# Semaphores cleared inside the next layer, the first layer's bridge and one expert layer's routing reordered

**Profile.** How to read it: one execution, slowest core, us unless ns; L and a number is a source line. 1 busy time by engine, 2 the same in 40 slices (tenths; PEclk the granted TensorE clock), 3 DMA queues, 4 the chain that set the end, 5 groups by cost and what they waited for, 6 DMA issues and landing times. The chain is left out here.

```text
span 941.2 us, 11919 instructions
## 1 busy us (share of the span) xinstructions
PE 736.9 (78%) x3192; PEld 507.1 (54%) x3193; DVE 426.5 (45%) x1190; ACT 198.5 (21%) x428; POOL 275.1 (29%) x247
## 2 busy tenths in 40 slices
PE   4979989989359377579769999785539987678986
PEld 2544434466337277557547777553337775443354
DVE  6838757762478745433241111624421116545410
ACT  4730000033112000046404444010002221102020
POOL 3888882000100187888340000100012216100000
PEclk8988989989659755579969999897559995798957
DMA  5979996079127423333122120000749972000001
GB/s 125 178 237 181 186 177 141 2 112 191 26 90 158 94 69 86 84 85 81 39 68 57 56 67 22 30 1 0 244 138 296 291 223 61 23 1 0 1 1 28
DMA packets 68705, 92.86 MB, mean 99 GB/s; under 512 B 23998, under 2 KB 53829, under 8 KB 67697
## 3 DMA queue, kind: packets, MB, share of 16 engines
q1 hardware_dynamic: 41710, 58.39, 25.8%
q0 software_dynamic: 22912, 26.42, 12.1%
q10 hardware_dynamic: 4026, 7.36, 2.4%
HBM read 83.71 MB, written 8.26 MB: 98 GB/s over the span
## 5 line engine op out<-in xcount | busy, mean ns | idle before, releaser
L1030 POOL DMA_INDIRECT l1g_G<-l_nodes,srci x80 | 102.8, 1285 | 30.5 <-issue 24.1
L543 PE MATMUL ps<-l0e_msg,l0e_oh 125*125 125x512 f32 x192 | 92.7, 631 | 1.2 <-DVE l0e_msg L474 1.1
L543 PEld LDWEIGHTS ps<-l0e_msg,l0e_oh 125*125 125x125 f32 x192 | 36.3, 197 | 41.7 <-issue 41.2
L1185 PE MATMUL ps<-l1g_wg,er_flat 125*125 125x257 f32 x192 | 49.5, 405 | 10.9 <-ACT l1g_wg L1049 7.9
L1305 DVE SCALAR_TENSOR_TENSOR l1f_acc<-ps,l1f_gate,l1f_acc 125x256 f32<-125x256 f32 x40 | 19.4, 484 | 84.2 <-PE ps L1279 84.2
L1294 ACT ACTIVATE l1f_h<-ps,l1f_coefs 128x313 f32<-128x313 f32 (+1 forms) x64 | 39.3, 613 | 56.5 <-PE ps L1283 56.5
L1185 PEld LDWEIGHTS ps<-l1g_wg,er_flat 125*125 125x125 f32 x192 | 35.9, 195 | 17.5 <-issue 12.1
L344 POOL DMA_INDIRECT mask_s<-l_nodes,srci x32 | 41.3, 1291 | 9.7 <-issue 9.7
L1724 POOL DMA_INDIRECT l2f_xb<-l_nodes,l2f_who_i x18 | 17.2, 955 | 86.7 <-PE ps L1919 58.9
L1930 PE MATMUL ps<-l2f_xT,l2f_w 128*128 128x128 f32 x272 | 35.8, 287 | 4.6 <-issue 2.9
L1173 PE MATMUL ps<-l1g_at,ident 80*125 80x125 f32 x160 | 34.8, 420 | 5.2 <-DVE l1g_tick L1118 4.7
(11 more groups left out here) (499 smaller groups left out, 1387.5 us busy)
## 6 DMA issues: line engine op xcount, KB each, us to landing
l2f_w<-in_l2f_w SPq DMA_DIRECT2D x34, 512.0 KB, 4.8
er_flat<-in_edge_attr SPq DMA_DIRECT2D x20, 480.0 KB
l1f_w<-in_l1f_w SPq DMA_DIRECT2D x24, 256.0 KB
er_flat<-in_edge_attr SPq DMA_DIRECT2D x4, 1200.0 KB
er_flat<-end_rows SPq DMA_DIRECT2D x2, 2343.8 KB
l_results<-l2f_empty SPq DMA_DIRECT2D x1, 3328.0 KB
mask_s<-end_rows SPq DMA_DIRECT2D x1, 2343.8 KB
l_results<-l2f_yb ACTq DMA_DIRECT2D x17, 128.0 KB, 4.5
```

The source lines that it names most:

```text
L543: nc.tensor.matmul(m.ps[0:TP, bass.ds(tile, 1), :].rearrange("p b c -> p (b c)"), oh[b][:, u, k * TP:(k + 1) * TP], msg[b][:, u, :, :].rea ...
L1030: pool.indirect_dma_start(out=G[:, e, :], out_offset=None, in_=table, in_offset=bass.IndirectOffsetOnAxis(ap=m.srci[:, e:e + 1], axis=0),) ...
L1185: nc.tensor.matmul(m.ps[0:TP, bass.ds(tile, 1), 0:C + 1].rearrange("p b c -> p (b c)"), oh[:, h, u, k * TP:(k + 1) * TP], wg[h][:, u, :], ...
```

**Timings so far.**

| | before |
|---|---|
| median of 3 runs | 941.11 us (940.62 to 943.65) |
| the profiled execution | 943.19 us, span 941.2 us |
| TensorE busy | 736.9 us, 78% of the span |
| VectorE busy | 426.5 us, 45% |
| GpSimd busy | 275.1 us, 29% |
| ScalarE busy | 198.5 us, 21% |
| mean granted TensorE clock | 0.823 |

**Computes.**

```python
x = x + _L0_gnn_ref(_layernorm(x, axis=-1), edge_attr_256, edge_attr_54, edge_attr_18, edge_index, ...)
x = x + _L0_ffn_ref(_layernorm(x, axis=-1)[None], ...)[0]
x = x + _L1_gnn_ref(_layernorm(x, axis=-1), edge_index, edge_attr_128, ...)
x = x + _L1_ffn_ref(_layernorm(x, axis=-1)[None], ...)[0]
x = x + _L2_gnn_ref(_layernorm(x, axis=-1), edge_index, ...)
x = x + _L2_ffn_ref(_layernorm(x, axis=-1)[None], ...)[0]
x = x + _L3_gnn_ref(_layernorm(x, axis=-1), edge_index, ...)
x = x + _L3_ffn_ref(_layernorm(x, axis=-1)[None], ...)[0]
```

```python
def _L1_ffn_ref(x, Wr, br, W1, ...):
    w = jax.nn.softmax(feat @ Wr + br, axis=-1)
    h = jnp.einsum('bfd,edh->bfeh', x, W1) + b1
    h = jax.nn.relu(_bn(h, g1, be1, m1, v1))
    h = jnp.einsum('bfeh,ehk->bfek', h, W2) + b2
    h = jax.nn.relu(_bn(h, g2, be2, m2, v2))
    y = jnp.einsum('bfeh,ehd->bfed', h, Wo) + bo
    return jnp.einsum('bfed,fe->bfd', y, w)
```

**Patch.** A layer's semaphores are no longer cleared behind its block. They are put on a list, GpSimd clears them as its first work in the next layer, with no barrier behind it, and their numbers are given free one layer later. `Stage.clear_stale` stands at the start of GpSimd's program in the seven later layers and in the block that stores the result.

In the first layer, the zeroing ahead of the tally is split up among earlier waits; the two banks with the counts of the last node tile (`rest`) are finished and copied out first, and the first features wait only for them; ScalarE and VectorE share the other copies; features and tally signal through their own matmuls or the mark that is left. In the second expert layer the first pair of experts is taken out of the loop, and the routing matmuls and the exponential stand behind its first layer of matmuls.

```diff
 class Stage:
 
 
+    stale = []
+    cleared = []
+
     def __init__(self, nc, ctx, name):
         self.nc, self.ctx, self.name = nc, ctx, name
         self.made = {}
-        ctx.callback(self.clear)
-
-    def clear(self):
+        ctx.callback(self.retire)
+
+    def retire(self):
 
         if self.made:
-            self.nc.clear_and_free_semaphores(list(self.made.values()))
-            self.nc.all_engine_barrier()
+            for sem in Stage.cleared:
+                self.nc.release_semaphore(sem)
+            Stage.cleared = []
+            Stage.stale = Stage.stale + list(self.made.values())
+
+    @staticmethod
+    def clear_stale(nc):
+
+        old = {sem.num: sem for sem in Stage.stale}
+        for first in sorted(old):
+            if first - 1 not in old:
+                last = first
+                while last + 1 in old:
+                    last += 1
+                nc.gpsimd.dma_reset(range(first, last + 1))
+                nc.gpsimd.sem_clear(range(first, last + 1))
+        Stage.cleared = Stage.cleared + Stage.stale
+        Stage.stale = []
...
-                        sp.wait_ge(s(f"feat_used{h}"), i + 1)
+                        sp.wait_ge(s("f1_made"), i * 2 * GATES + (2 * h + 2))
...
                     if q >= 4:
-                        act.wait_ge(s(f"count_used{q % 4}"), q // 4)
+                        act.wait_ge(s(f"ohd_free{q % 4}"), q // 4 + 1)
...
-                for q in range(2):
-                    steepen(q)
                 norm_scalar(nc, m, act, st, bank=4)
-                for q in range(2, NQ):
+                for q in range(NQ):
                     steepen(q)
                 act.dma_start(m.rows[:, :], A["rows"][None, :].to_broadcast([P, NROW])).then_inc(s("rows_in"), 16)
+                act.wait_ge(s("rest_counted"), 1)
+                nc.scalar.activation(countT[:, 0:4, 4 * TP:N], m.ps[0:TP, 5, :].rearrange("p (t n) -> p t n", t=4)[:, :, 0:TP],
+                                     ACT.Copy).then_inc(s("rest_out"), 1)
+                nc.scalar.activation(countT[:, 4, 4 * TP:N], m.ps[0:TP, 6, 0:TP], ACT.Copy).then_inc(s("rest_out"), 1)
                 act.wait_ge(s("counted"), 1)
-                for t in range(NT):
+                for t in range(3):
                     nc.scalar.activation(countT[:, t, 0:4 * TP], m.ps[0:TP, t, 0:4 * TP], ACT.Copy).then_inc(s("countT"), 1)
-                nc.scalar.activation(countT[:, 0:4, 4 * TP:N], m.ps[0:TP, 5, :].rearrange("p (t n) -> p t n", t=4)[:, :, 0:TP],
-                                     ACT.Copy).then_inc(s("countT"), 1)
-                nc.scalar.activation(countT[:, 4, 4 * TP:N], m.ps[0:TP, 6, 0:TP], ACT.Copy).then_inc(s("countT"), 1)
...
+                st.credit(dve, "fg0", "fg1")
                 dve.wait_ge(s("counted"), 1)
-                st.credit(dve, "fg0", "fg1")
+                for t in range(3, NT):
+                    nc.vector.tensor_copy(countT[:, t, 0:4 * TP], m.ps[0:TP, t, 0:4 * TP]).then_inc(s("countT"), 1)
                 with dve.Fori(0, NQ // TURN) as i:
...
                 pe.wait_ge(s("wf"), 2)
+                zero_banks(nc, m, 2, 512, start=True)
+                zero_banks(nc, m, 4, 512, start=True, first=3)
                 pe.wait_ge(s("xnT_done"), XNT)
+                zero_banks(nc, m, 7, 512, start=True, first=4)
                 pe.wait_ge(s("tables"), 1)
-
-                zero_banks(nc, m, 7, 512, start=True)
+                zero_banks(nc, m, 3, 512, start=True, first=2)
...
                         for_windows(pe, word, h % 2, m.windows, i * 4 + h, tally)
                         mark(nc, m).then_inc(s(f"ohd_free{h}"), 1)
-                        mark(nc, m).then_inc(s(f"count_used{h}"), 1)
-                zero_banks(nc, m, 7, 512, start=False).then_inc(s("counted"), 1)
-                pe.wait_ge(s("countT"), NT + 2)
-                zero_banks(nc, m, NT, 512, start=True)
+                zero_banks(nc, m, 7, 512, start=False, first=5).then_inc(s("rest_counted"), 1)
+                zero_banks(nc, m, NT, 512, start=False).then_inc(s("counted"), 1)
 
...
                         pe.wait_ge(s(f"fg{v}"), q + 1)
                     for v in range(2):
                         for u, (k0, k1) in enumerate(FEET):
-                            nc.tensor.matmul(m.ps[0:TP, 5 + u, v * C:(v + 1) * C], feat[r][k0:k1, v, :], wf[k0:k1, :],
-                                             start=True, stop=True).then_inc(s("f1_made"), 1)
-                    mark(nc, m).then_inc(s(f"feat_used{r}"), 1)
+                            ins = nc.tensor.matmul(m.ps[0:TP, 5 + u, v * C:(v + 1) * C], feat[r][k0:k1, v, :], wf[k0:k1, :],
+                                                   start=True, stop=True)
+                            if v:
+                                ins.then_inc(s("f1_made"), 1)
...
+                pe.wait_ge(s("rest_out"), 2)
                 features(0)
+                pe.wait_ge(s("countT"), NT)
+                zero_banks(nc, m, NT, 512, start=True)
                 for q in range(NQ):
...
         @block.gpsimd
         def _(pool):
+            Stage.clear_stale(nc)
             steps = Steps(pool, s("pool"))
             norm_pool(nc, m, pool, st, steps)
...
-    def tensor(self, nc, m, pe, s, i, bufs, hT):
+    def first_of(self, layer):
+
+        return min(k for k, u in enumerate(self.units) if u[0] == layer)
+
+    def tensor(self, nc, m, pe, s, i, bufs, hT, between=None):
         for k, (layer, e, part, c) in enumerate(self.units):
+            if between and k == self.first_of(1):
+                pe.wait_ge(s(f"free{(k + 3) % 8}"), self.before(k + 3, i))
+                between((k + 3) % 8)
             pe.wait_ge(s(f"free{k % 8}"), self.before(k, i))
+            if between and k == self.first_of(1) + 3:
+                pe.wait_ge(s("scores_taken"), 1)
...
-    def scalar(self, nc, m, act, s, i, hT, coef):
+    def scalar(self, nc, m, act, s, i, hT, coef, between=None):
         for k, (layer, e, part, c) in enumerate(self.units):
+            if between and k == self.first_of(1):
+                between()
             if layer < len(self.hidden):
...
-def gate_tensor(nc, m, pe, s, wr, ne):
+def gate_tensor(nc, m, pe, s, wr, ne, bank=3, first=0):
...
-            ins = nc.tensor.matmul(m.ps[0:TP, 3, t * ne:(t + 1) * ne], m.xnT[:, k, t * TP:(t + 1) * TP], wr[:, k, :],
+            ins = nc.tensor.matmul(m.ps[0:TP, bank, first + t * ne:first + (t + 1) * ne], m.xnT[:, k, t * TP:(t + 1) * TP], wr[:, k, :],
...
         @block.scalar
         def _(act):
             norm_scalar(nc, m, act, st)
-            act.wait_ge(s("exp_in"), 1)
-            nc.scalar.activation(gate[:, :, :], score[:, :, :], ACT.Exp).then_inc(s("exp_out"), 1)
-            act.wait_ge(s("coefs"), 2)
-            with act.Fori(0, NE // 2) as i:
+
+            def routing():
+                act.wait_ge(s("coefs"), 2)
+                act.wait_ge(s("exp_in"), 1)
+                nc.scalar.activation(gate[:, :, :], score[:, :, :], ACT.Exp).then_inc(s("exp_out"), 1)
+
+            act.wait_ge(s("coefs"), 1)
+            plan.scalar(nc, m, act, s, 0, hT, coef, between=routing)
+            with act.Fori(1, NE // 2) as i:
                 plan.scalar(nc, m, act, s, i, hT, coef)
             gate_turned(nc, m, act, s, gateT, NE)
...
         @block.tensor
         def _(pe):
             norm_tensor(nc, m, pe, st)
-            gate_tensor(nc, m, pe, s, wr, NE)
-            pe.wait_ge(s("scores_taken"), 1)
-            with pe.Fori(0, NE // 2) as i:
+            pe.wait_ge(s("xnT_done"), XNT)
+            plan.tensor(nc, m, pe, s, 0, bufs, hT,
+                        between=lambda bank: gate_tensor(nc, m, pe, s, wr, NE, bank=bank, first=LOGITS))
+            with pe.Fori(1, NE // 2) as i:
                 plan.tensor(nc, m, pe, s, i, bufs, hT)
...
             done = last.enter_context(nc.semaphore("stored"))
             block = last.enter_context(nc.Block())
+
+            @block.gpsimd
+            def _(pool):
+                Stage.clear_stale(nc)
```

More of the change, by code:

```diff
@@ L460, in _ @@
                                 dve.wait_ge(s(f"gate{r}"), turn * 32 + 32)
-                                dve.wait_ge(s("f1_made"), i * 4 * TURN + (4 * h + 4))
+                                dve.wait_ge(s("f1_made"), i * 2 * TURN + (2 * h + 2 + 2 * GATES))
                             nc.vector.tensor_tensor(fg[v][:, :, :], m.ps[0:TP, 5:7, v * C:(v + 1) * C],
@@ L479, in _ @@
             def _(pe):
-                st.credit(pe, "msg_used0", "msg_used1", *[f"feat_used{h}" for h in range(GATES)])
+                st.credit(pe, "msg_used0", "msg_used1", *["f1_made"] * (2 * GATES))
                 pe.wait_ge(s("per_group"), 1)
@@ L955, in for_windows, with zero_banks @@
     window(0)
-def zero_banks(nc, m, banks, width, start):
-    for b in range(banks):
+def zero_banks(nc, m, banks, width, start, first=0):
+    for b in range(first, banks):
```

(5 more changed lines are left out.)

**Effect.** The edit saved 2.7% of the run time.

| | before | after |
|---|---|---|
| median | 942.2 us (940.62 to 943.65, 4 runs) | 917.13 us (916.11 to 917.52, 4 runs) |
| ratio | | 0.9734 (95% interval 0.9692 to 0.9775) |
| span of the profiled execution | 941.2 us | 915.7 us |
| TensorE busy | 736.9 us | 725.0 us |
| mean granted TensorE clock | 0.823 | 0.838 |

The kernel is 25 us faster.

What follows compares the result with a forecast made beforehand. TensorE was taken to bound the first layer around the change, VectorE and then GpSimd's rstd the layer boundaries. Gains of 8.5 (first layer), 4 (boundaries), 2.5 (store) and 1 us (routing) sum to 16, giving 925 us, between 918 and 932.

Steps and rivals of the forecast that it cites:

- the bridge: First layer, between tally and first features: of 5.6 us of waiting and zeroing, about 4.5 us leave the path.
- the store: Before the final store, two semaphore clears leave the path whole: 2.5 us gained.
- the routing: Second expert layer: TensorE's 0.57 us wait goes and the small matmuls run in a warmer stream: 1 us.
- The marks: First layer: twenty leave the sums, twenty the tally, at about half of at most 0.16 us each: 3 us.
- The early zeroing: Start of the first layer: 3.21 us of zeroing move into waits, counted as 1 us because the tally needs VectorE's one-hot.
- A start of a layer: Layer boundaries: GpSimd's clear now runs ahead of rstd, so each gains about 0.6 us, seven of them 4 us.
- The feared scattering: Late release breaks a clear into four 1.2 us runs; rstd 3.6 us later at seven layers, 25 us, 950 us; slower 0.02.

Runs made afterwards that it cites:

- the second comparison: The changed kernel with nothing altered, timed again in turns with the kernel before: 922.69 us against 944.39, ratio 0.9787.

**Why the prediction was right and wrong.**

The change made the kernel 25 us faster in the first comparison (917.13 us against 942.2, ratio 0.9734) and 21 us in the second (922.69 us against 944.39, ratio 0.9787). The forecast was 925 us with a lower bound of 918: the direction was right, the gain was forecast too small.

The main cause of the gain is the waiting and the work that left the path at the places that were changed, 17.6 us of the 25.5 by which the spans of the two profiled executions differ (about 1.7 us of it is the granted clock at the bridge, told below). The largest single piece is the bridge of the first layer, where the counts are copied out of PSUM and five banks are zeroed between the layer's two passes, the tally and the sums over 20 quads of edges. From the end of the tally to the end of the first quad's sums it fell from 19.8 to 13.1 us. With only the bridge put back into the changed kernel, the sums again began 13.4 us after the tally, in place of 7.5, and the kernel took 932.71 us; its trace holds 5.5 us more than the changed kernel's in two stretches that this edit leaves alone. Next are the clears, 8.1 us (6.3 at seven starts of layers, 1.8 at the store); then the routing, 1.7 us. With the clears alone moved, the first three starts gave 0.8, 0.7 and 1.6 us and the store 1.8; with the routing alone moved, its layer became 2.2 us shorter.

Step by step:

- *The bridge was forecast at 4.5 us: 5.6 us of waiting and zeroing leave, about one comes back in copies on VectorE.* Both pieces were right: up to the sums it gave 5.9 us, and VectorE began its first product about 0.8 us after the features were made, as it had the copies to do first. What the forecast lacked is the clock: the first eight features, which had stood behind the wait and the zeroing, took 2.07 us at a granted clock of 0.50, and now take 1.13 us at 1.00. Another 0.8 us are the first quad's sums, 5.6 us at a granted clock of 0.64 in place of 6.4 us at 0.56.
- *The marks, tiny matmuls that signal a quad as done, were forecast at 3 us, half of 0.16 us for each of forty.* The price was right for the sums and the count was wrong. A quad of the sums in which TensorE did not wait went from 4.87 to 4.78 us, 0.09 us for its mark; in the four others that wait it was not gained, and the quads other than the first and the eleventh gained 0.6 us together. In the tally the mark that left had stood beside one that stays: the two took 0.18 us, the one takes 0.16. TensorE's busy time in the tally fell by 0.24 us, and the tally did not get shorter.
- *The early zeroing was forecast at 1 us.* The tally began 1.5 us earlier, behind a wait of 3.01 us for VectorE's first one-hot, but took 37.4 us in place of 36.6; with 0.2 us of lead from before the change taken off, 0.5 us are left for early zeroing and tally together.
- *A start of a layer was forecast at 0.6 us, seven of them at 4 us, as the clear would hold back GpSimd's `rstd`.* It did so by 0.7, 0.4, 0.3 and 0.2 us at four starts, and at the other three `veps`, the step ahead of `rstd`, followed the aggregation by 0.09 us as before. The seven gave 6.3 us; the start behind two clears gave 1.61 us by itself. What is left of the wait is mostly the block's own barrier, 0.54 us. The feared scattering did not come: 27 runs of numbers were cleared where there had been 30. The price of a clear, 1.2 us, was read at the first boundary, where it is three runs (251.7 to 252.9 us in the kernel before); at the second graph layer a clear of two runs took 0.4 us (320.9 to 321.3), about as long as the aggregation that hides it.
- *The store was forecast at 2.5 us.* 1.8 us.
- *The routing was forecast at 1 us: a wait of 0.57 us goes, and the small matmuls run faster behind the others.* The layer went from 121.5 to 119.8 us, and to 119.3 us with the routing alone changed. The small matmuls take 2.25 us in place of 4.37 us, but the experts' first 32 matmuls, now in their place behind the layer norm, take 11.15 us in place of 10.12.

The step that failed is one that the sum does not have: it held every unchanged stretch to the time it had in the one trace of before, and so put its change at nothing. The terms that were forecast came to 17.6 us where 16 were forecast, and that they came so close is luck in part: the marks gave 2.4 us less than forecast, the bridge and the starts 2.2 and 2.3 us more. Against the trace of before, unchanged code gave 7.7 us more: the eleventh quad of the first layer 3.5 us, the third graph layer 2.3 us, the last layer 1.5 us, all others 0.4 us. In the eleventh quad 1.3 us are a shorter wait of TensorE for VectorE (1.41 us in place of 2.69); VectorE had stood still just before, at the return of its loop, for 7.39 us in place of 8.85, and the profile shows nothing that it waited for. The rest is the granted clock: the same matmuls ran at 1.00 where it had been 0.68 over the quad. Over the third graph layer the clock was 0.95 in place of 0.90 (in the kernel before 0.50 in its last 6 us). In the last layer TensorE ran at 0.50 from 911.3 to 921.5 us in the kernel before, 10.2 us, and from 889.4 to 896.2 us in the changed one, 6.8 us. That the first two of these stretches were at a low level in the kernel before is not a property of the code that the change removed: with the clears alone moved and the first layer as before, the eleventh quad took 7.4 us; with the bridge put back and the rest changed it took 10.6 us; and the third graph layer took between 45.1 and 55.6 us in eight traces.

What stays open is whether the changed kernel owns its good clock. Its two traces both had it in both stretches, and its whole time in the second comparison lies between the 17.6 us of the placed terms and the 25 us of the first comparison. The parts of the change, timed alone, do not add up to it either (ratios 0.9964 for the clears, 0.992 for the first layer and 1.0038 for the routing); in the traces of the first and the last of them the third graph layer took about 8 us more than in the kernel before. Filling two of TensorE's waits with idle matmuls in the kernel before, meant to settle it, gave 942.21 us against 942.56 and settled nothing.

**What to carry to other kernels.**

Where a barrier follows a piece of housekeeping, ask what must really wait for it: here nothing but the reuse of the numbers did, and moving it off the barrier gave 8.1 us over eight places. At a bridge between two passes, look for the smallest part of the result that the next pass needs first, finish that part, and let the rest run beside the next pass.

A forecast from one trace should carry the spread of the unchanged stretches with it: find those that run at a low granted clock, price them at either level, and widen the range by that. Read a part's own size at its place in the trace, as a whole time can hide 2 us behind 8 us of clock.

**What the runs showed of the hardware.**

TensorE's clock fell to 0.50, that is 1.2 of 2.4 GHz, in the middle of a stream of matmuls with no gap. In the kernel with the clears alone moved, TensorE was busy for all of 619.0 to 637.2 us, and its granted clock was 0.95 in the first 6 us of it and 0.50 in the next 12. In the kernel before, the same stream ran at 1.00 from 622 to 636 us. The Trainium skill, page "TensorE: Matmul & The Clock Gate", section "What's actually happening", says that a hardware block sets the clock by how busy TensorE has been recently. The low clock after waits agrees with that, as over the eleventh quad of the kernel before (0.68, TensorE busy 8.25 of 10.8 us); the fall near 625 us differs from it, as TensorE was fully busy when it came. What causes it was not found.

```profile
130.80:141.60 10.80, 8.25 (x20) 3.85 (x22) 9.07 (x15) 0.00 (x0) 8.67 (x8) 0.68 0.86 170
```

The line above is the window of that eleventh quad in the kernel before; with the clears alone moved, the same quad took 7.40 us at 1.00. The whole time goes with the clock from one execution to the next: with nothing altered, the kernel before took between 936.94 us, at a mean granted clock of 0.829, and 950.17 us, at 0.813, in one series.
